# A four-layer transformer on one core: order of work in the last expert loop, router rows in two halves, and one GpSimd power moved

**Profile.** One profiled execution on the slowest core, in us unless ns is written; L12 is line 12 of the kernel. 1 busy time (PEld: TensorE's weight loads), 2 busy tenths in 40 slices (PEclk: granted clock), 3 DMA queues, 4 the chain that ended last, 5 costly groups with the idle time before them and its releaser, 6 DMA issues.

```text
span 1039.4 us, 15352 instructions
## 1 busy us (share of the span) xinstructions
PE 782.6 (75%) x5375; PEld 545.4 (52%) x5378; DVE 621.3 (60%) x1690; ACT 412.7 (40%) x983; POOL 313.4 (30%) x375
## 2 busy tenths in 40 slices
PE   7898799987999558777798999998964543265560
PEld 4675455566888457654455555554532322164550
DVE  3553766665887464345578797887847775722231
ACT  2441243331211112111868888888935432011110
POOL 2401000002332035526127053441132321167762
PEclk9998999999999779988889999999966655578885
DMA  8500000000000367963000000000048002035445
GB/s 317 158 1 1 0 1 1 1 1 1 1 2 10 136 208 257 270 201 100 8 1 12 2 2 12 2 2 2 2 182 360 0 1 81 20 74 84 78 69 147
DMA packets 30856, 72.86 MB, mean 70 GB/s; under 512 B 6806, under 2 KB 17751, under 8 KB 29404
## 3 DMA queue, kind: packets, MB, share of 16 engines
q1 hardware_dynamic: 22332, 56.67, 15.5%
q0 software_dynamic: 8448, 15.21, 7.6%
HBM read 57.69 MB, written 14.17 MB: 69 GB/s over the span
## 4 chain that ended last, share of the span: by engine, by line
PE 50%; DVE 20%; issue 9%; ACT 8%; DMA 6%; POOL 5%; SPq 1%; DVEq 0%; POOLq 0%; ACTq 0%
PE psum L1883 5%; PE psum L712 4%; PE psum L1384 3%; PE psum L1835 3%; PE psum L1901 3%; PE psum L1861 3%; PE psum L743 2%; PE psum L1121 2%; DMA ffn_region<-in_f_experts_dram 2%; ACT attn_region L1992 2%; DVE attn_region L2069 2%; PE psum L1061 2%; DMA l_sums<-ffn_region,scratch 1%; PE psum L362 1%; POOL scratch L2788 1%
## 5 line engine op out<-in xcount | busy, mean ns | idle before, releaser
L1992 ACT ACTIVATE attn_region<-attn_region 128x256 f32<-128x256 f32 x256 | 126.6, 500 | 5.8 <-DVE attn_region L2074 5.2
L2069 DVE CUSTOM_DVE_ANT_0 attn_region<-psum,attn_region 128x256 f32<-128x256 f32 x256 | 93.1, 420 | 36.1 <-PE psum L1861 32.2
L1883 PE MATMUL psum<-ident,attn_region 128*128 128x128 f32 x640 | 106.9, 291 | 10.0 <-ACT scratch L2005 8.7
L1883 PEld LDWEIGHTS psum<-ident,attn_region 128*128 128x128 f32 x640 | 69.2, 144 | 62.6 <-issue 46.4
L1434 DVE SCALAR_TENSOR_TENSOR scratch<-scratch,psum 128x256 f32<-128x256 f32 x36 | 15.2, 421 | 129.4 <-ACT scratch L1421 129.4
L201 POOL TENSOR_TENSOR ln_rstd<-ln_mv,minus_half 128x2 f32<-128x2 f32 x20 | 14.1, 706 | 234.6 <-DVE ln_mv L185 215.7
L2005 ACT ACTIVATE scratch<-psum 128x512 f32<-128x512 f32 x120 | 69.6, 588 | 21.2 <-PE psum L1883 21.1
L712 PE MATMUL psum<-ffn_region,xT 128*128 128x512 f32 x128 | 61.0, 614 | 0.0
L1783 POOL TENSOR_TENSOR scratch<-attn_region 128x512 f32<-128x512 f32 x16 | 20.4, 1274 | 131.3 <-ACT attn_region L1995 130.1
L2796 POOL DMA_INDIRECT l_sums<-ffn_region,scratch x32 | 50.6, 1580 | 26.1 <-DVE ffn_region L2921 18.8
L1901 PE MATMUL psum<-scratch,attn_region 128*32 128x128 f32 x1024 | 55.2, 288 | 0.9 <-ACT scratch L2011 0.9
(11 more groups left out here) (391 smaller groups left out, 1856.3 us busy)
## 6 DMA issues: line engine op xcount, KB each, us to landing
ffn_region<-in_f_experts_dram SPq DMA_DIRECT2D x33, 384.0 KB, 5.3
attn_region<-in_f_experts_dram SPq DMA_DIRECT2D x4, 3072.0 KB, 20.3
l_expert_rows<-prob SPq DMA_DIRECT2D x16, 256.0 KB, 4.7
ffn_region<-in_f_w_dram SPq DMA_DIRECT2D x1, 2048.0 KB, 11.9
attn_region<-in_l_wo_dram SPq DMA_DIRECT2D x1, 2048.0 KB, 20.5
attn_region<-in_l_w_dram SPq DMA_DIRECT2D x1, 1536.0 KB, 6.5
ffn_region<-in_f_gate_dram SPq DMA_DIRECT2D x1, 1408.0 KB, 6.0
attn_region<-in_l_w_dram SPq DMA_DIRECT2D x4, 256.0 KB, 5.5
```

What stands on the lines that cost most here:

```text
L1883: ins = pe.transpose(l2_pt_ps[n % 2][:, t * P:(t + 1) * P], probs[:, t, g * P:(g + 1) * P], ident[:, :])
L1992: ins = act.activation(ps, ps, ACT.Exp, bias=l2_neg[:, u % 2, r, g:g + 1], accum_out=l2_sum[:, j, h:h + 1])
L2069: st.mark(dve.tensor_tensor_reduce(out=l2_prob[:, u % 2, g, r * S:(r + 1) * S], in0=l2_sc[g][:, r * S:(r + 1) * S], in1=l2_mask[:, b % 2, ...
```

**Timings so far.**

| | before |
|---|---|
| median of 3 runs | 1050.04 us |
| profiled execution, own time | 1042.37 us |
| its span in the trace | 1039.4 us |
| TensorE busy | 782.6 us (75%) |
| VectorE busy | 621.3 us (60%) |
| ScalarE busy | 412.7 us (40%) |
| GpSimd busy | 313.4 us (30%) |
| layer 2 feed-forward and summary layer | about 767 to 876 us |
| router of the last part | about 878 to 905 us |
| gathers and scatters of the last loop | 904.74 to about 1024.6 us |

**Computes.**

```python
# layer 2, feed-forward: quantised rows and weights
h = silu(xq @ gate) * (xq @ up);  x += tanh(g) * (quantised rms_norm(h) @ down)
# layer 3, summary: a decayed scan over the context, averaged to one row per batch
y = layernorm(x) + summary[b];    x += tanh(g) * (layernorm(y) * gamma + beta)
# layer 3, feed-forward: 32 experts + 32 idle ones, the best 8 of each row, 128 places in each expert
scores = softmax(xf @ w_cls.T);   top 8 of scores + bias
w = w / w.sum() * 1.5
for each expert e: rows of its tokens -> silu(rows @ gate) * (rows @ up) @ down
out[token] = sum(w * y_expert) * (1 + sum of the weights of idle experts)
```

**Patch.** In the layer 2 feed-forward GpSimd's power for the summary layer's second norm goes ahead of the inner rows' norm. In the router, marks, products and row numbers are made for experts 0 to 15 and then for experts 16 to 31, with the row weights between them; one copy of the taken marks falls away, and the gathered rows get memory of their own. In the last loop the shared helpers are replaced: TensorE does gate_up(i+1), down(i), then the transposes of pair i+2, ScalarE the tanh before the transposed rows, VectorE the finished rows before the next hidden rows. Cut to its core:

```diff
@@ l2_ffn_gpsimd
+                if b >= 1:
+                    power(l3_rstd[:, 1, :], l3_mv[:, 1, :, 1], (LN_2, b - 1))
                 if b < B:
                     hidden_norm(b, 1)
                 if b >= 1:
-                    power(l3_rstd[:, 1, :], l3_mv[:, 1, :, 1], (LN_2, b - 1))
                     power(l3_rstd[:, 2, :], l3_mv[:, 2, :, 1], (LN_R, b - 1))
...
@@ l3_ffn_gpsimd
-            pool.wait_ge(s_f3_dve, ROWS)
+            pool.wait_ge(s_f3_dve, ROWS_A)
             pool.wait_ge(s_stored, 16 * STORES)
             for e in range(XSLOTS):
                 gather(e)
             for e in range(E3):
                 scatter(e)
+                if e + XSLOTS == HALF3:
+                    pool.wait_ge(s_f3_dve, ROWS_B)
                 if e + XSLOTS < E3:
                     gather(e + XSLOTS)
...
@@ l3_ffn_tensor (found(h), slots(h): the products of one half)
+            found(0)
+            slots(0)
+            found(1)
...
-            pe.wait_ge(s_f3_dve, ROWS)
-            pairs_tensor(pe, FIRST3, TURNED3, GATHERED3, 0, PAIRS3, xg, xgT, hid3, None,
-                         lambda i, k: f3_w[:, 2 * i + k, :], weights_ready)
+            turn_rows(0)
+            slots(1)
+            turn_rows(1)
+            pe.wait_ge(s_f3_dve, ROWS_B)
+            gate_up(0)
+            for i in range(PAIRS3):
+                if i + 1 < PAIRS3:
+                    gate_up(i + 1)
+                down(i)
+                if i + 2 < PAIRS3:
+                    turn_rows(i + 2)
...
@@ l3_ffn_scalar
+            for h in range(2):
+                act.wait_ge(s_f3_dve, HIGHS[h])
+                of_half = is_high[:, :, half3(h), :].rearrange("p t e h -> p t (e h)")
+                act.activation(of_half, of_half, ACT.Copy, scale=at_plus_1).then_inc(s_f3_act, 1)
...
+            for i in range(PAIRS3):
+                if i + 1 < PAIRS3:
+                    tanh(i + 1)
+                if i + 2 < PAIRS3:
+                    turn_out(i + 2)
...
@@ l3_ffn_vector
-            st.done(dve.tensor_tensor(c_rest, c_rest, c_biased, ALU.not_equal))
-            dve.tensor_copy(taken_b, c_rest[:, :, 0:E3]).then_inc(s_f3_dve, 1)
-            st.done(dve.tensor_copy(taken, c_rest[:, :, 0:E3]))
-            st.done(dve.tensor_tensor(c_rest, c_rest, c_prob, ALU.mult))
+            dve.tensor_tensor(taken_b, c_rest[:, :, 0:E3], c_biased[:, :, 0:E3], ALU.not_equal).then_inc(s_f3_dve, 1)
+            st.done(dve.tensor_tensor(c_taken, c_rest, c_biased, ALU.not_equal))
+            st.done(dve.tensor_tensor(c_rest, c_taken, c_prob, ALU.mult))
...
+            marks(0)            # is_high and is_low of experts 0 to 15
...                             # the five steps on not_yet, found_in and empty
+            packed(0)           # spread_at, packed_at, wide_at of the half
...                             # the four steps of c_weight, counted by WEIGHTS
+            rows_of(0)          # slot_row of the half, counted by ROWS_A
+            marks(1)
+            packed(1)
+            rows_of(1)          # ROWS_B
...
-            pairs_vector(dve, FIRST3, PAIRS3, act3, hid3, rows_out)
+            hidden(0)
+            for i in range(PAIRS3):
+                dve.wait_ge(s_dn3, FIRST3 + i + 1)
+                rows_out(i)
+                if i + 1 < PAIRS3:
+                    hidden(i + 1)
```

More of the change, by code:

```diff
@@ L2707, in flamingo @@
         c_weight = scratch.take([P, NT, E3])
-        taken = scratch.take([P, NT, E3])
+        c_taken = scratch.take([P, NT, EZ])
         taken_b = scratch.take([P, NT, E3], BF16)
@@ L2722, in flamingo @@
         assert scratch.at <= XN_ALL
-        scratch.restart()
         xg = scratch.take([P, XSLOTS, ROW3])
         xgT = scratch.take([P, 2, 2, C, P])
+        scratch.restart()
         hid3 = scratch.take([P, 2, 2, P])
@@ L2738, in flamingo @@
         s_f3_dve = sem("l3_router_vector_made")
-        TAKEN, HIGHS, LOWS, WEIGHTS, WIDE, ROWS = range(1, 7)
+        TAKEN, HIGHS_A, LOWS_A, WIDE_A, WEIGHTS, ROWS_A, HIGHS_B, LOWS_B, WIDE_B, ROWS_B = range(1, 11)
+        HIGHS, LOWS, WIDE, ROWS = (HIGHS_A, HIGHS_B), (LOWS_A, LOWS_B), (WIDE_A, WIDE_B), (ROWS_A, ROWS_B)
         s_f3_pe = sem("l3_router_tensor_made")
-        PLACES, FOUND_A, FOUND_B, SLOTS_TURNED = range(1, 5)
+        PLACES, FOUND_A, SLOTS_A, FOUND_B, SLOTS_B = range(1, 6)
+        FOUND, SLOTS = (FOUND_A, FOUND_B), (SLOTS_A, SLOTS_B)
         s_f3_act = sem("l3_router_scalar_made")
-        CASTS, HIGHS_AT = 2, 3
+        CASTS, HIGHS_AT = 2, (3, 4)
         STORES = 8
@@ L2749, in flamingo @@
         upto_ps = bank(5)[:, 0:NT * E3]
-        found_ps = [bank(2)[:, 0:HALF3 * LO3], bank(3)[:, 0:HALF3 * LO3]]
-        slot_ps = bank(4)[:, 0:E3]
+        found_ps = [bank(2)[:, 0:HALF3 * LO3], bank(7)[:, NT * E3:NT * E3 + HALF3 * LO3]]
+        slot_ps = [bank(4)[:, 0:HALF3], bank(0)[:, 0:HALF3]]
+        half3 = lambda h: slice(h * HALF3, (h + 1) * HALF3)
         def f3_prefetch_sync(sp):
@@ L2818, in l3_ffn_tensor, with found, slots @@
             ins.then_inc(s_f3_pe, 1)
[L2820 to L2823, removed]
+            def found(h):
+                pe.wait_ge(s_f3_dve, LOWS[h])
+                pe.wait_ge(s_f3_act, HIGHS_AT[h])
                 for t in range(NT):
-                    ins = pe.matmul(found_ps[h], is_high[:, t, half, :].rearrange("p e h -> p (e h)"),
-                                    is_low[:, t, half, :].rearrange("p e l -> p (e l)"), start=(t == 0), stop=(t == NT - 1))
+                    ins = pe.matmul(found_ps[h], is_high[:, t, half3(h), :].rearrange("p e h -> p (e h)"),
+                                    is_low[:, t, half3(h), :].rearrange("p e l -> p (e l)"), start=(t == 0), stop=(t == NT - 1))
                 ins.then_inc(s_f3_pe, 1)
[L2828 to L2832, removed]
+            def slots(h):
+                pe.wait_ge(s_f3_dve, WIDE[h])
+                pe.matmul(slot_ps[h], wide_at[:, h, :, :].rearrange("p h l -> p (h l)"), of_block,
+                          start=True, stop=True).then_inc(s_f3_pe, 1)
+            found(0)
+            slots(0)
+            found(1)
             def weights_ready(pe, i):
@@ L2836, in weights_ready, with turn_rows, gate_up, down @@
                     pe.wait_ge(s_expert[2 * i // GROUP3], 16 * (F3_W0 + 1))
-            pe.wait_ge(s_f3_dve, ROWS)
-            pairs_tensor(pe, FIRST3, TURNED3, GATHERED3, 0, PAIRS3, xg, xgT, hid3, None,
-                         lambda i, k: f3_w[:, 2 * i + k, :], weights_ready)
+            def turn_rows(i):
+                for e in (2 * i, 2 * i + 1):
+                    pe.wait_ge(s_xg[e % XSLOTS], 16 * (GATHERED3 + e // XSLOTS + 1))
+                pe.wait_ge(s_gT_out, TURNED3 + i - 1)
+                for k in range(2):
+                    for c in range(C):
+                        ins = pe.transpose(gT_ps[i % 2][:, k, c, :], xg[:, (2 * i + k) % XSLOTS, c * P:(c + 1) * P], ident[:, :])
+                ins.then_inc(s_gT, 1)
+            def gate_up(i):
+                weights_ready(pe, i)
+                pe.wait_ge(s_gT_out, TURNED3 + i + 1)
+                pe.wait_ge(s_hid3, FIRST3 + i - 1)
+                for k in range(2):
+                    for a in range(2):
+                        for c in range(C):
+                            at = (2 * c + a) * P
+                            ins = pe.matmul(gu3_ps[i % 2][:, k, a, :], f3_w[:, 2 * i + k, at:at + P], xgT[:, i % 2, k, c, :],
+                                            start=(c == 0), stop=(c == C - 1))
+                ins.then_inc(s_gu3, 1)
+            def down(i):
+                pe.wait_ge(s_hid3, FIRST3 + i + 1)
+                pe.wait_ge(s_y3, 2 * (FIRST3 + i - 1))
+                for k in range(2):
+                    ins = pe.matmul(dn3_ps[i % 2][:, k, :], hid3[:, i % 2, k, :], f3_w[:, 2 * i + k, 2 * D:3 * D],
+                                    start=True, stop=True)
+                ins.then_inc(s_dn3, 1)
+            turn_rows(0)
[9 more added lines that the diff above has]
+                    turn_rows(i + 2)
         def l3_ffn_scalar(act, turns):
@@ L2847, in l3_ffn_scalar, with turn_out, tanh @@
             act.activation(c_prob, c_prob, ACT.Exp).then_inc(s_rexp, 1)
[L2848 to L2852, removed]
+            for h in range(2):
+                act.wait_ge(s_f3_dve, HIGHS[h])
+                of_half = is_high[:, :, half3(h), :].rearrange("p t e h -> p t (e h)")
+                act.activation(of_half, of_half, ACT.Copy, scale=at_plus_1).then_inc(s_f3_act, 1)
+            def turn_out(i):
+                act.wait_ge(s_gT, TURNED3 + i + 1)
+                act.wait_ge(s_gu3, FIRST3 + i - 1)
+                act.activation(xgT[:, i % 2, :, :, :].rearrange("p e c s -> p (e c s)"),
+                               gT_ps[i % 2].rearrange("p e c s -> p (e c s)"), ACT.Copy).then_inc(s_gT_out, 1)
+            def tanh(i):
+                act.wait_ge(s_gu3, FIRST3 + i + 1)
+                act.wait_ge(s_hid3, FIRST3 + i - 1)
```

(58 more changed lines are left out.)

**Predicted.** The prediction took VectorE to bound the summary layer's stretch and the router, and GpSimd's own issue the last loop. Its terms, 7.4 + 3 + 8.2 = 18.6 us, took 1050.0 to 1031.5 us, range 1020 to 1041.

**After the run.** The kernel now needs 1.5% less time.

The changed kernel takes 1030.86 us (median of 4 runs, 1028.0 to 1034.68) against 1051.49 us before (4 runs, 1041.43 to 1054.94). The ratio to before is 0.9849, 95% interval 0.9801 to 0.9897: faster by 1 to 2%, about 16 us, where the medians differ by 20.6. Some executions fall in a slower state; ratios and intervals here leave them out, while medians take in all runs (one slow run among the 13 of the kernel before, one among the 4 with the weights' store earlier). The profiled execution took 1029.15 us, its span is 1027.3 us. First part of the page of the changed kernel: busy time, share and instructions of each engine.

What follows compares the result with a forecast made beforehand.

Steps and rivals of the forecast that it cites:

- the moved power: Layer 2 feed-forward, summary layer: VectorE's wait behind the inner norm goes in three of four batches, 3 x 2.47 = 7.4 us.
- the router: Router: halved marks bring the first gather from 904.74 to about 900, the weights' store holds it at about 902; 3 us.
- the loop: Last loop: GpSimd's issue bounds it at 3.22 us a step; 24 steps fall from 85.4 to 77.2, saving 8.2 us.
- The first gate product waits for the second half's row numbers: Router's end: TensorE's first gate product is held by the second half's row numbers; part of the 3 us counted there.
- One pair more of slack: Last loop: the down product ahead of the transposes gives scatters one pair more of slack, so 8.2 us go.
- The last eight scatters stay: End of the last loop: the last eight scatters wait for one another's landing and keep their time; no gain counted.
- Rows out ahead of the hidden rows may put 1.9 us into each pair: Last loop, slower case: about 1.9 us in each of 16 pairs adds 30 us, time 1061; slower by over 2%: 0.03.

**Why the prediction held, and which of its terms were off.**

The prediction was 1031.5 us by three terms, 7.4 us for the moved power, 3 us for the router, 8.2 us for the loop, 18.6 us in all. The changed kernel took 1030.86 us, against 1051.49 before. From the start of the layer 2 feed-forward to the end, the part that the change touches, its trace is 18.6 us shorter (272.1 to 253.5). The two main causes are the order of TensorE's work in the last loop (8.8 us of its stretch) and the order of GpSimd's powers (8.0 us); undoing them one at a time gives 7.3 and 8.0 us back and leaves the other's stretch as it is within 0.4 us. The router gave 3.1 us up to the first scatter.

- *VectorE waits for the second power behind the inner norm, three times 2.47 us, and all of it shows.* Right, and the term was a little small because one wait was taken for all three. With the old order of the powers put back, the waits were 2.47, 2.70 and 2.81 us and the stretch 110.79 us instead of 102.83, the sum of the waits to 0.1 us. That VectorE sets the pace there is too strong: in this stretch of the kernel before it was busy for 72.25 of 110.81 us and also waited for TensorE, three waits of which were 8.8 (in four parts), 6.2 and 4.0 us. Those stayed as they were (8.8, 6.2 and 4.0 us in the changed kernel), so no other wait took the freed time over.
- *Marks by halves bring the first gather forward, but the weights' store holds it at about 902 instead of 904.74; 3 us in all.* The mechanism is right: the gather came 2.4 us sooner after the router's first reduction (26.65 to 24.27), which is 902.4 on the clock of the kernel before, 3.3 us after its row numbers were there, and with the weights' steps moved ahead of five others it came another 2.4 us sooner. The size of this term is the least certain. Counted to the first scatter, five kernels with the halves take 38.1 to 40.1 us, two without them 41.5 and 41.8: 1.4 to 3.7 us. A sixth kernel with the halves, in which ScalarE and VectorE keep their old loops, takes 41.2, as its first rows go out 2.1 us later. Part of that spread is TensorE: the first two pairs' gate products took 4.73 us in the changed kernel's trace and 5.86 us in the one with the old powers.
- *The first gate product waits for the second half's row numbers.* This step missed. In the changed kernel they were there at 906.68, and the transposes ahead of the gate products started only at 907.70, 2.9 us after the issue of the gather whose rows they turn.
- *The loop is bound by GpSimd's own issue at 3.22 us a step, and what exceeds it comes from the down product behind the transposes of gathers just issued.* Right: 24 steps fell from 85.40 to 76.62 us, 3.19 us each, with no wait left on GpSimd. With only TensorE's order put back they took 83.96 us; with only VectorE's put back 76.64; with TensorE's order alone new 76.60. So TensorE's order is enough for the whole gain, and with it the orders of ScalarE and VectorE add nothing to the steady loop. Without it, the other two new orders go with 83.96 us instead of 85.40; no run separates those 1.4 us from the spread of TensorE's clock.
- *One pair more of slack.* Too simple, and the runs correct it twice. It was not the gather as such that made GpSimd wait but TensorE's three pieces of work between the gather's landing and the rows, and only for every second pair. In the kernel before the six pairs ahead of the waits needed 5.42, 5.15, 5.01, 4.96, 6.21 and 5.75 us from transposes to rows, and the five pairs between them 3.66 or 3.67 us, with no wait after them. The long ones came after TensorE had stood idle for 4.0 to 6.2 us and ran at a mean granted clock of 0.52 to 0.73 of full speed, the short ones at 1.00. The waits, less the 0.30 us that stand ahead of every scatter, were 1.56, 1.20, 1.06, 0.96, 2.29 and 1.77 us: 8.8 in all, the whole gain, and each 0.2 to 0.3 us less than what its pair took above 3.66. So by these rows the old order cost time only because the slower clock lengthened its path (an estimate; no run held the clock at full speed). The new order takes that path away from the scatter. The second correction: with only TensorE's order new, VectorE still waited for the gather through ScalarE, which by the argument of slack should have cost the 8 us again; it cost nothing, as the path was 2.37 us.
- *The last eight scatters stay.* They took 17.33 us against 15.86 in the two traces, from one landing of 5.29 us; in six other changed kernels, of which five have the new TensorE loop, they took 15.4 to 16.1. The step holds as far as one trace of each can say, and this 1.5 us difference would have been misread without the other traces.
- *Rows out ahead of the hidden rows may put 1.9 us into each pair.* This was the way to a slower kernel and did not happen: putting VectorE's old order back moved the loop by 0.02 us. VectorE did wait for the landing of old scatters, 0.5 to 0.9 us in six of the pairs up to scatter 24, but no scatter up to the 24th waited for it.

That the prediction came within 1 us of the median owes something to luck. All three terms were a little small: 8.0, 3.1 and 8.8 us make 19.9, and the 18.6 us came out because the last scatters took 1.5 us longer in that one trace (and the end 0.2 us less). It was counted from 1050.0, where the kernel before then had 1051.49. The code ahead of the change, the same in all kernels, took 767 to 782 us in eight traces, and the two shortest, 767.3 and 767.5, are those with the old order of the powers. If that is more than chance, the moved power gains less than its 8.0 us in the whole kernel; the time with it undone, 1032.91 us in a median of runs from 1027.65 to 1041.85, doesn't settle it. Times of single versions (1028 to 1037 us for those with one part undone) rank them poorly: the kernel with the old router has a median 2.7 us below the changed one, whose touched part is 0.3 us shorter.

The two windows of the kernel before that show the clock, columns as in the page: busy time of each engine, then TensorE's granted clock, DMA share and GB/s. The first is a pair without a wait behind it, the second one with 1.50 us of it. The two rows under them are the second pair's transposes, after 4.61 us of idle time, and its rows, 5.15 us later. In the stretch of these transposes alone (941.97 to 943.00) the granted clock is 0.50, the lower of the two levels, 1.2 GHz.

```profile
933.90:938.70 4.80, 3.28 (x24) 2.86 (x24) 1.77 (x5) 0.98 (x2) 4.16 (x3) 1.00 0.33 58
941.90:948.10 6.20, 4.77 (x24) 4.34 (x24) 1.63 (x4) 0.98 (x2) 3.79 (x4) 0.74 0.56 90
```
```profile
941.97 1.09 PE L1363 MATMUL psum<-ident,scratch 128*128 128x128 f32 x4 [4.61 <-issue]
...
947.12 0.87 DVE L2921 TENSOR_SCALAR ffn_region<-psum,scratch 128x256 f32<-128x256 f32 x2
```

**What to carry to other kernels.**

When an engine in the middle of a loop waits for data that was only just asked for, look at what stands behind that wait in its program order: work whose inputs are long there should go first. Moving one group of transposes behind two groups of products cut 8.8 us without changing any work, and with it in place reordering the engines around it cut nothing more. Look at the granted clock of the pieces in that path too: here they alone were slow behind a long idle time, and the waits were as long as that made them. When one part of a long kernel is changed and the untouched part varies by more than the gain, cut both traces at marks that both have, and compare the stretches: here the stretch with the moved power repeated to 0.6 us over six traces and the loop to 0.05 us over the six with the new TensorE order, while the untouched opening varied by 14. Stretches that a clock change or a landing falls into repeat less well: the one from first gather to first scatter took 14.1 to 16.9 us in five kernels that have the same router.

**What the runs showed of the hardware.**

GpSimd's small powers and its gathers took longer beside some passes of VectorE. The power L2374 took 0.69 or 0.70 us as a rule, and 1.26 to 1.28 us the four times that it started 0.17 us behind VectorE's product of two 128x704 tiles (0.89 us), in the kernel before and again four times in the changed one. Beside a VectorE pass of the same kind with one input in PSUM (L2589 of the changed kernel, 0.95 us) it took 0.69. One of the four:

```profile
811.05 0.89 DVE L2597 TENSOR_TENSOR scratch<-scratch 128x704 f32<-128x704 f32 x1
811.22 1.26 POOL L2374 TENSOR_TENSOR scratch<-scratch,minus_half 128x2 f32<-128x2 f32 x1 [3.30 <-DVE scratch L2613]
```

The Trainium skill, page "SBUF — State Buffer", section "Who interferes with whom", says that a VectorE instruction with two SBUF inputs contends with a GpSimd instruction that reads SBUF, and that the order of issue decides which of the two is held up. The power agrees with both: it started second and was the longer one, 1.26 us against 0.69, while the product kept its 0.89. With the weights' store earlier, the first two gathers, issued beside VectorE's marks (1.22 and 2.29 us, also two SBUF inputs), took 1.83 and 1.74 us instead of 1.11 and 0.95: that is 1.5 us of the 2.4 us by which the first gather had come sooner. The same section infers that such an instruction leaves GpSimd's making of descriptors alone; these two gathers may speak against it for an indirect gather, but in one trace only, and no run here took the marks away to settle it.

By the estimate above, TensorE's clock made the loop's waits as long as they were. After 4.0 to 6.2 us of standing idle its next pair ran slower (for the pair shown, gate products of 3.02 us in the kernel before and of 3.62 us with the old TensorE loop, against 1.95 us for the pair after it), which lengthened the very path for which GpSimd then waited. In the changed kernel such slower pairs are still there, 2.9 to 3.8 us for some gate products at a mean granted clock of 0.71 or less, but no wait of GpSimd follows them. They came behind idle times of 2.1 to 2.5 us there, and other pairs behind 2.15 us ran at 1.00, so the idle time just ahead of a pair doesn't settle its clock by itself.
